# Row maxima turned on VectorE and moved by DMA, one piece of weights per pair of heads on GpSimd

**Trace summary.** The page is one execution under the profiler, slowest core; times in us unless marked ns, Lnnn a source line. Parts: engine busy times, 40 slices in busy tenths (PEclk is TensorE's granted clock), DMA queues, the critical chain, the costliest instruction groups (busy, mean ns, idle before and its releaser), DMA issues.

```text
span 1380.9 us, 26539 instructions
## 1 busy us (share of the span) xinstructions
PE 1267.6 (92%) x8129; PEld 943.5 (68%) x8130; DVE 796.8 (58%) x1845; ACT 641.9 (46%) x1230; POOL 610.1 (44%) x929
## 2 busy tenths in 40 slices
PE   5888999999999999899999878199999999999997
PEld 3545666666656656566666557188888888888886
DVE  3564765666657656567666644255555555555553
ACT  4364564564654645554655632033433333334332
POOL 2333443443463563553544562334445444544442
PEclk9568999999999999999999989599999999999999
DMA  7112313313334434333333459286552225352221
GB/s 282 62 46 77 127 55 123 117 50 132 103 64 114 105 85 93 111 65 114 115 73 108 78 80 132 44 300 202 162 175 44 42 38 174 55 163 35 42 26 11
DMA packets 64973, 138.78 MB, mean 101 GB/s; under 512 B 13283, under 2 KB 35302, under 8 KB 64626
## 3 DMA queue, kind: packets, MB, share of 16 engines
q0 software_dynamic: 31072, 67.47, 20.5%
q1 hardware_dynamic: 33826, 70.32, 17.8%
HBM read 88.20 MB, written 51.54 MB: 101 GB/s over the span
## 4 chain that ended last, share of the span: by engine, by line
PE 62%; DMA 17%; POOL 8%; ACT 5%; issue 4%; DVE 4%; POOLq 0%; SPq 0%; DVEq 0%; ACTq 0%
PE bank L717 56%; DMA w_rest<-in_w_all 11%; DMA wsplit<-w_rest 6%; PE bank L1001 4%; POOL w_rest L1627 3%; ACT probs_t L1177 2%; DVE nmax L1433 2%; POOL id_table L1644 1%; ACT q_sb L1184 1%; POOL w_high L1625 1%; POOL wsplit L1631 1%; PE bank L993 1%; POOL probs_t L1608 1%; DMA id_table<-route_sb,slot_id 1%; ACT ot_sb L1193 0%
## 5 line engine op out<-in xcount | busy, mean ns | idle before, releaser
L1433 DVE TENSOR_REDUCE nmax<-bank 128x1 f32<-128x512 f32 (+3 forms) x512 | 221.0, 483 | 121.1 <-PE bank L717 119.6
L1177 ACT ACTIVATE probs_t<-bank 128x512 f32<-128x512 f32 (+1 forms) x384 | 181.2, 525 | 116.0 <-PE bank L717 115.7
L1215 ACT ACTIVATE g<-z 128x512 f32<-128x512 f32 x142 | 89.8, 632 | 268.6 <-DVE z L1559 268.6
L717 PE MATMUL bank<-wst,g1t_high 128*128 x568 | 182.1, 402 | 0.9 <-DVE g1t_low L1544 0.9
L1697 POOL DMA_INDIRECT out<-y_sb,sid x71 | 114.3, 1610 | 144.1 <-DVE y_sb L1580 58.9
L1608 POOL TENSOR_SCALAR_AFFINE_SELECT probs_t<-probs_t 128x256 f32<-128x256 f32 x256 | 98.0, 411 | 151.5 <-ACT probs_t L1177 151.1
L1559 DVE TENSOR_TENSOR z<-bank,b_sb 128x512 f32<-128x512 f32 x142 | 98.1, 691 | 66.9 <-PE bank L717 56.3
L717 PE MATMUL bank<-q_sb,k_sb 64*128 64x512 f32 (+3 forms) x512 | 92.8, 397 | 24.6 <-ACT probs_t L1177 15.4
L717 PEld LDWEIGHTS bank<-wst,g1t_high 128*128 128x128 f32 x568 | 101.5, 188 | 19.2 <-issue 1.1
L717 PE MATMUL bank<-wst,g2t_high 128*128 x568 | 110.2, 292 | 1.5 <-DVE g2t_low L1544 1.5
L717 PE MATMUL bank<-wst,g1t_low 128*128 x284 | 111.1, 391 | 0.0
(11 more groups left out here) (209 smaller groups left out, 2875.2 us busy)
## 6 DMA issues: line engine op xcount, KB each, us to landing
wst<-wsplit SPq DMA_DIRECT2D x8, 4096.0 KB, 14.2
w_rest<-in_w_all POOLq DMA_DIRECT2D x64, 256.0 KB, 3.0
wsplit<-w_high POOLq DMA_DIRECT2D x64, 256.0 KB
wsplit<-w_rest POOLq DMA_DIRECT2D x64, 256.0 KB
hrows<-h_sb SPq DMA_DIRECT2D x8, 528.0 KB, 9.3
x_in<-in_xT SPq DMA_DIRECT2D x8, 512.0 KB, 5.1
wb_raw<-in_lora_wb SPq DMA_DIRECT2D x8, 512.0 KB, 3.7
x1t<-in_xT SPq DMA_DIRECT2D x8, 512.0 KB, 4.2
```

The costliest lines, as they stand in the source:

```text
L717: return nc.tensor.matmul(*a, **k)
L1177: taken(nc.scalar.activation(probs_t[:, (2 * g + half) % PT_SLOTS, S * u:S * u + width], at(n, rd)[:, 0:width], ACT.Exp), n, rd)
L1215: nc.scalar.activation(g[:, :], z[:, :], ACT.Gelu).then_inc(s_g, 1)
L1433: ins = V.tensor_reduce(nmax[:, g % 2, half, i:i + 1], at(n, rd)[:, cols], AX.X, ALU.max, negate=True)
```

**Timings so far.**

| what | value |
| --- | --- |
| median of 3 runs | 1369.67 us |
| profiled execution, its own time | 1383.24 us |
| its span | 1380.9 us |
| TensorE busy | 1267.6 us, 92% |
| VectorE busy | 796.8 us, 58% |
| ScalarE busy | 641.9 us, 46% |
| GpSimd busy | 610.1 us, 44% |
| TensorE idle ahead of P times V, for the masked probabilities | 6.1 us |
| GpSimd idle ahead of the cast of a piece, for its load | 156.6 us |
| attention rounds, from the first to the last product with the maxima | 39.5 to 801.0 us |

**Task.**

```python
# x [8, 512, 256]; 16 heads of 16; one expert id per batch row
c = einsum(x, cond_weight[itok]) + cond_bias[itok]
q, k, v = heads(c @ W_Q), heads(c @ W_K), heads(c @ W_V)
scores = q @ k.T / 16 ** 0.5            # causal, 512 x 512 for each head
probs = softmax(scores)                 # exp(s - row maximum) / its sum
x = x + concat(probs @ v) @ W_o
h = lora_mlp(x, itok)                   # 256 -> 1024 -> 256, common and own LoRA
# 8 experts, top 2 of a softmax gate
ffn = gelu(gelu(h @ w1[n] + b1[n]) @ w2[n] + b2[n]) @ w3[n] + b3[n]
out = x + sum(top_gate * ffn)
```

**Patch.** The product with the identity goes, with its bank in the score ring and ScalarE's two copies. VectorE puts the high and low parts side by side, turns them in blocks of 32 by 32, and the SP queue moves them with four transfers for each pair (16 descriptors of 128 bytes each) into rows 24, 56, 88 and 120 of q_sb; the layout of the heads' dimensions in q_sb and k_sb follows, through `sel` and `marks`. GpSimd loads one piece between the two maskings of every pair and splits it behind the second, instead of one in every two pairs and four at the end of a round. The scatters, before two after every second pair and three rounds late, are now eight at a round's end and two rounds late. Late `nn` and `nr` products take two other banks.

```diff
@@ -73,9 +73,9 @@
 CHUNKS = len(SCORE_CHUNKS)
 PT_AT = {0: 0, 3: S, 1: S + P, 2: 2 * S}
 PT_COLS = 2 * S + 2 * P
-M_ROW = 32
-MM_COLS = P + 2 * TB
-M_LAG, ST_LAG, PV_LAG, NORM_LAG, SCALE_LAG = 4, 5, 12, 20, 21
+M_AT = 24
+M_COLS, M_TILE = 4 * TB, 32
+ST_LAG, PV_LAG, NORM_LAG, SCALE_LAG = 5, 12, 20, 21
 STEPS = NORM_LAG + 2 + 6 * (QUADS - 2)
 
 
...
@@ -178,17 +177,15 @@
     for name in opening(attends, feeds):
         take(name, "linear")
     for step in range(STEPS):
-        score, late, m, quad, norm, scale = work_at(step) if attends else (None,) * 6
+        score, late, quad, norm, scale = work_at(step) if attends else (None,) * 5
         for half in range(2) if score is not None else ():
             take(("s", *score, half), "score")
         for half in range(2) if late is not None else ():
             take(("st", *late, half), "st")
-        if m is not None:
-            take(("m", m), "score")
         if norm is not None:
-            take(("nn", norm), "score")
+            take(("nn", norm), "score" if step < TAIL_STEP else "end")
         if scale is not None:
-            take(("nr", scale), "score")
+            take(("nr", scale), "score" if step < TAIL_STEP else "end")
         for name, piece in fillers_at(step, attends, feeds, leads):
             if piece == 0 and name[0] not in ("bo", "gate", "softmax"):
                 take(name, "led" if name[0] in ("lq", "lk") else "early" if step < ST_LAG else "tail" if step >= TAIL_STEP else "filler")
...
@@ -537,10 +537,13 @@
 
         key_tiles_width = [sum(S - kb * P for kb in chunk) for chunk in KEY_CHUNKS]
 
-        def m_parts(part):
-
-            return (mm_sb[:, 0:P].rearrange("p (h c) -> p h c", h=2)[:, :, M_ROW:M_ROW + 2 * TB]
-                    .rearrange("p h (i s) -> p h i s", s=2)[:, :, :, part])
+        def m_part(g, part):
+
+            return m_parts[:, g % 2, 0:M_COLS].rearrange("p (h s i) -> p h s i", h=2, s=2)[:, :, part, :]
+
+        def rows_landed(eng, n):
+
+            eng.wait_ge(s_mrows[n % 2], 16 * TB * (n // 2 + 1))
 
         before_b = [Round.total(i) for i in range(8)]
         ID_BANK = 1
@@ -606,6 +609,16 @@
                 sp.dma_start(wst[:, (1 - r) % W_SLOTS, :, :].bitcast(F32),
                              wsplit[r:r + 1, :, :, :].rearrange("o p h n -> (o p) h n"),
                              max_dma_last_dim=4 * W_RUN).then_inc(s_w, 16)
+
+            def give_rows(rd, *pairs):
+
+                for g in pairs if rd.b is not None else ():
+                    n = rd.b * PAIRS + g
+                    sp.wait_ge(s_mturned, n + 1)
+                    for a in range(TB):
+                        sp.dma_start(q_sb[M_AT:P:M_TILE, g, :].bitcast(F32)
+                                     .rearrange("h (i a e) -> h i a e", a=TB, e=M_TILE)[:, :, a, :],
+                                     m_turned[a * M_TILE:a * M_TILE + M_COLS, n % 2, :]).then_inc(s_mrows[n % 2], 16)
 
             def turn(rd, last=False):
                 if rd.b is None:
@@ -635,6 +648,7 @@
                         for o in range(KD):
                             drained(sp, ("next", o), Round(rd.p))
                     load_in(b1_, e_next)
+                give_rows(rd, 0, 1)
                 if rd.p is not None:
                     wait_for(rd, free, x1s, v_x1)
                     if rd.b is not None:
@@ -647,15 +661,19 @@
                             filled(sp, n, rd)
                             sp.dma_start(wide[:, 0, :], bias[0:wide.shape[2]].partition_broadcast(P)).then_inc(s_bias, 16)
                     if rd.b is not None:
+                        give_rows(rd, 2)
                         filled(sp, ("hid", KF - 1), rd)
                         sp.wait_ge(s_x1out, 16 * (rd.p + 1) + 1)
                         load_lora_first(e)
+                        give_rows(rd, *range(3, PAIRS))
                         wait_for(rd, full, hs, v_h)
                         load_lora_last(e)
                     sp.wait_ge(s_hdone, v_hdone)
                     sp.sem_inc(s_tick, 1)
                     sp.dma_start(hrows[bass.ds(p * S, S), :].rearrange("(t p) d -> p t d", p=P),
                                  h_sb[:, :, :]).then_inc(s_hout, 16)
+                else:
+                    give_rows(rd, *range(2, PAIRS))
 
             e0 = expert_of(0)
             load_in(0, e0)
...
@@ -901,7 +919,7 @@
                     if late is not None:
                         g, u = late
                         if u == 0:
-                            drained(pe, ("m", g), rd)
+                            rows_landed(pe, b * PAIRS + g)
                         for half in range(2):
                             vacant(pe, ("st", g, u, half), rd)
                         for c, (kb, cols) in enumerate(key_tiles(u)):
@@ -911,14 +929,6 @@
                                          q_sb[r:r + STRIP, g, kb * P:S], start=True, stop=True, skip_group_check=True)
                                 if c == len(KEY_CHUNKS[u]) - 1:
                                     done(ins, n, rd)
-                    if m is not None:
-                        n = ("m", m)
-                        vacant(pe, n, rd)
-                        pe.wait_ge(s_msplit, b * PAIRS + m + 1)
-                        for i in range(TB):
-                            ins = mm(at(n, rd)[:, i * P:(i + 1) * P], mm_sb[:, 2 * i:2 * i + P], id_r[:, :],
-                                     start=True, stop=True)
-                        done(ins, n, rd)
                     if norm is not None:
                         n = ("nn", norm)
                         vacant(pe, n, rd)
@@ -1155,9 +1165,6 @@
                         nc.scalar.copy(wv_high[:, :, :], wv_raw[:, :, :]).then_inc(s_prep_high, 1)
                     if p is None and n == ("qs", 0):
                         act.wait_ge(s_sel_f, 32)
-                        nc.scalar.copy(id_r[:, :], id_f[:, :])
-                        nc.scalar.activation(mm_sb[:, :], sel_f[:, :, :].rearrange("p s c -> p (s c)")[:, 0:MM_COLS],
-                                             ACT.Identity, scale=0.0)
                         nc.scalar.copy(sel_sb[:, :, :], sel_f[:, :, :]).then_inc(s_sel, 1)
                     take(rd, n)
                 for step in range(STEPS):
...
@@ -1176,13 +1183,6 @@
                             filled(act, n, rd)
                             taken(nc.scalar.activation(probs_t[:, (2 * g + half) % PT_SLOTS, S * u:S * u + width],
                                                        at(n, rd)[:, 0:width], ACT.Exp), n, rd)
-                    if m is not None:
-                        n = ("m", m)
-                        filled(act, n, rd)
-                        for half in range(2):
-                            rows = slice(STRIP * half + M_ROW, STRIP * half + M_ROW + 2)
-                            ins = nc.scalar.copy(q_sb[rows, m, :], at(n, rd)[rows, :])
-                        taken(ins, n, rd)
                     for n_fill, piece in rd.fillers(step):
                         take(rd, n_fill, piece)
                     if quad is not None and quad % 2 == 0:
@@ -1390,6 +1390,7 @@
                 for before, n in zip([None] + rd.opening, rd.opening + [None]):
                     if p is None and n == ("qs", 0):
                         dve.wait_ge(s_sel_f, 32)
+                        V.memset(m_parts[:, :, M_COLS:M_TILE].bitcast(F32), 0.0).then_inc(s_mzero, 1)
                     if p is None and n == ("q", 0):
                         for w, (low, raw, high) in enumerate(((wq_low, wq_raw, wq_high), (wk_low, wk_raw, wk_high),
                                                               (wv_low, wv_raw, wv_high))):
@@ -1414,8 +1415,8 @@
                         if step == LAST_PRE + 1:
                             give_slots(rd, 0)
                         continue
-                    score, _, m, _, norm, scale = work_at(step)
-                    quad = work_at(step - 1)[3]
+                    score, _, _, norm, scale = work_at(step)
+                    quad = work_at(step - 1)[2]
                     if quad is not None and quad % 2 == 1:
                         n = ("pv", quad)
                         drained(dve, ("pv", quad - 1), rd)
@@ -1435,12 +1436,17 @@
                             taken(ins, n, rd)
                         if u == CHUNKS - 1:
                             drained(dve, ("s", g, u, 1), rd)
-                            if g > 0:
-                                filled(dve, ("m", g - 1), rd)
-                            V.tensor_copy(m_parts(0), nmax[:, g % 2, :, :]).then_inc(s_mhigh, 1)
-                            dve.wait_ge(s_mhigh, b * PAIRS + g + 1)
-                            V.tensor_tensor(m_parts(1), nmax[:, g % 2, :, :], m_parts(0).bitcast(F32), ALU.subtract
+                            n = b * PAIRS + g
+                            V.tensor_copy(m_part(g, 0), nmax[:, g % 2, :, :]).then_inc(s_mhigh, 1)
+                            dve.wait_ge(s_mhigh, n + 1)
```

(63 more changed lines are left out.)

**Estimate beforehand.** GpSimd's serial cycle per piece was to be the new limit: seven rounds lose some 30 to 35 us, net of the maxima's gain, the last wins about 4 to 8, 25 us in sum: 1394 us, range 1345 to 1428.

**Effect.** The edit cost 6.4% of the run time.

The kernel became slower: 1456.16 us (median of four runs, 1451.97 to 1459.6) against 1369.14 us before (also of four), a ratio of 1.0637 with a 95% interval of 1.06 to 1.0674. That is 87 us more, outside the range that was forecast.

A forecast was written before the change was run, and what follows sets the result against it.

The forecast's parts named there:

- The cycle of a piece: GpSimd, one piece of weights from load to next load: 8.73 us, no shorter among the heads, with maskings fitting its two waits.
- The time from the first to the last masking of a round: GpSimd, pair 0 to pair 7 in an attention round: about 63 us, against about 53 us before.
- The 5 us in hand: Slack before a round's last P times V: some 5 us, so a round loses about 5 us net of the maxima's gain.
- seven such rounds: Attention rounds taken to lose about 5 us each, some 30 to 35 us together.
- the last, which was to win 4 to 8 us: The last attention round, with four pieces: wins about 4 to 8 us.
- The work of TensorE at an unchanged clock: TensorE in the attention rounds: 256 removed products with mm_sb save some 43 us, 0.7 us per pair; a pair every 6.5 us.
- The maxima by transfer: A turn on VectorE and four small transfers, some 4 us to land, replace products and ScalarE's copies: just enough.
- The scatters: Scatters moved past a round's end: were hidden under the next opening, so moving them gives nothing.
- The strongest way to the other side: Masked triangles have far more slack at the products than 5 us, or pieces' waits overlap: near 1330 us; chance of faster 0.27.

**Why the prediction was wrong.**

The forecast was 1394 us in a range of 1345 to 1428, slower; it measured 1456.16. The direction and the serial cycle on GpSimd held; the slack it took off, and the price of the waits and of the removed products, did not. It forecast 25 us more where 87 came.

**The main cause** is that GpSimd splits one piece of weights behind each pair of heads. A piece is a serial cycle of load, cast, subtraction, two stores and their landing. That cycle takes 8.5 to 9.0 us in the fifth attention round of the trace after, behind a first one of 11.65 us, and TensorE did a pair in 6.9 to 7.2 us in five of the eight rounds of the kernel before. GpSimd's maskings of the triangles stand in the same order, so they come late, and P times V, done 32 times in the kernel, waits for them: 91.4 us in 27 waits, where the kernel before had 6.1 us in 2. In the first round, where TensorE itself needed 9.4 us a pair before, the waits are 0.5 us; in the six rounds behind it they are 11.1 to 16.3 us each, in the last, with four pieces, 7.3 us. TensorE's idle time grew by 84 us in all. The traces show this wait and this pace; that undoing the order of the pieces alone would give the time back was not tried.

**The cycle of a piece: right.** The prediction took 8.73 us from the pieces at a round's end before and held that it would not shrink among the heads. In the fifth round it is 8.5 to 9.0 us. Both maskings do fit into its waits.

**The time from the first to the last masking of a round: somewhat short.** Forecast were 63 us from the end of pair 0's second exponential. In the six rounds with eight pieces it is 66 to 71 us, 66 in the fifth (497.64 to 563.51 us). The first cycle of the fifth round took 11.65 us, as its load took 2 to 3 us longer than the others.

**The 5 us in hand: wrong.** The prediction let the last P times V of a round start 5 us later before it counted a loss. It gave no row for this, and the trace of before says otherwise: in the rounds 2 to 7 that product started 1.1 to 1.6 us behind the masking that it needs, and no product behind the first round more than 2.9 us. Nor is the end of the round the only place. After the change TensorE is held at the first P times V of the fifth round already (4.15 us), by only the second pair, and its stall delays the exponentials behind it. So a round with eight pieces did not lose 5 us: the six of them behind the first became 4.6 to 17.0 us longer, 13.3 on average. The other two steps of that sum missed as well. It counted seven such rounds, but the first became 2.6 us shorter, as TensorE was slower than GpSimd's cycle there; and the last, which was to win 4 to 8 us, became 1.9 us longer. The forecast of 25 us net, with 43 us taken off for the removed products, stands for 68 us of idle time. It grew by 84 us: 16 us too few.

**The work of TensorE at an unchanged clock: wrong, and the larger miss.** The prediction took the removed products off the busy time, about 43 us (11.3 us for 68 of them, times 256/68), and left all other work as it was. Busy time fell by 7.3 us only. Two terms are in this. P times V took 28 us more: it is 2.36 us long at full clock and 3.4 to 4.5 us with a stretch at the lower one, and the lower one met 25 of its 32 executions where it had met 10. And the removed products overlap their neighbours on TensorE; counted from start to next start they had held it for 34.3 us, 9 us less than the 43. All other products together fell by 0.9 us. The slower P times V came with the waits: 22 of the 27 that waited for GpSimd met the lower clock, all 14 behind the longest waits (3.58 to 6.01 us) among them. Without such a wait, 5 of 26 did in the rounds 2 to 8 of the kernel before. Over the whole run the clock fell from 0.949 to 0.925. The Trainium skill, "TensorE: Matmul & The Clock Gate", in the section on the clock gate, has TensorE drop to 1.2 GHz after idling and return to 2.4 GHz under sustained work. By that rule, the trace agrees for the long waits: 0.66 in the 5 us behind the wait of 4.15 us, 1.00 in the 8 us behind these; the 5 products without a wait for GpSimd are not of this kind. So most waits were charged twice: once for the idle time, and again because the product that waited then ran slower.

The misses together are 16 + 28 + 9 = 53 us, and with the 25 us that were forecast they give 78; less the 0.9 us by which all other products fell it is 77, the 76.7 us between the profiled spans. The median moved by 87 us; the profiled execution of before was 1383.24 us, 14 us above its median, and that of after 1459.6, 3 us above. These 11 us are the rest, within 1 us.

**The maxima by transfer: right.** They were taken as just in time. TensorE waited for them in seven places, 2.8 us ahead of products and 3.7 us ahead of weight loads, where it had waited 5.9 and 14.4 us for ScalarE's copies. The saved waits are part of the balance above, in which idle time grew by 84 us. ScalarE's busy time fell from 641.9 to 567.2 us and bought nothing that the trace shows: GpSimd, not ScalarE, is what P times V waited for.

**The scatters: right.** The prediction took them as hidden under the next opening, with nothing to gain by moving them, and the trace shows no gain. They did not cause the waits either: the second and third round waited 12.8 and 14.4 us before the first scatter was issued, at 342.6 us. Before, a load issued behind two scatters could keep GpSimd until 8.5 us after its issue (472.65 to 481.13 us), where after the change 3 us is usual. But the pieces that used to stand in the opening, where GpSimd had no masking to do, now stand where it has. Ahead of the fifth round it idled for 30.30 us in the opening: the room that the pieces had before.

**The strongest way to the other side** that it named was more slack at the product, with 1330 us. There was less slack instead, 1.1 to 1.6 us at the last product of a full round.

**What to carry to other kernels.**

An engine at 42% busy can set the pace, if its instructions wait in order for each other's transfers: count the serial cycle with its landings (8.7 us here for 3.5 us of the piece's instructions) and set it against the period of what it shares its order with (7.2 us). Read from the trace how much is in hand at every product that waits, not at the last one alone: here it was at most 2.9 us behind the first round, where 5 us had been assumed. Move such work into stretches where nobody waits for that engine, and leave single-buffered load and store loops out of the path of small urgent steps. When a change puts short waits in front of TensorE, price the products behind them at the lower clock too: here 84 us of added idle time came with 28 us of slower P times V. And price removed products from start to next start: here that was 34 us, where their durations had been added up to 43.

**What the runs showed of the hardware that was not expected.**

- A load of 256 KB took 3.0 us from issue to landing at the median and 2.9 at least, in both kernels, and the stores of a piece held the next load up for 1.45 to 1.5 us in most cycles of the fifth round even where 0.78 us of masking had run in between. The Trainium skill, "DMA: Bandwidth & Descriptors", in the section on the anatomy of one DMA, puts a fixed cost of about 2 us mostly down to the confirmation of the last byte. The trace agrees with the size: after the last store is issued it takes 0.78 + 1.46 = 2.2 us until the next load. What part of it is confirmation no run here shows.
- The lower clock costs one P times V 1.1 to 2.1 us (2.36 us without it, 3.4 to 4.5 us with it). Behind the wait of 4.15 us the next 5 us had 0.66 on average. Before, the stretch of 492 to 497 us that holds a P times V without a wait for GpSimd had 0.66 as well, behind 42 us in which TensorE was busy for 39.58. So a wait for GpSimd is not the only way to the lower clock, and what else leads there stays open.

The row of that stretch of the kernel before, with the one ahead of it (bounds and length; busy us and instructions of TensorE, its weight loads, VectorE, ScalarE and GpSimd; granted clock, DMA share, GB/s):

```profile
450.00:492.00 42.00, 39.58 (x318) 27.31 (x318) 29.33 (x78) 28.66 (x57) 24.27 (x44) 1.00 0.41 103
492.00:497.00 5.00, 4.58 (x38) 1.79 (x38) 2.99 (x11) 2.30 (x4) 2.21 (x2) 0.66 0.09 18
```
